# Two-layer transformer block: when alpha's small operations run, and which engine copies the first q1 and v1

## The chip, the cores and the metric

The kernel runs on one core of one Trainium2 chip. The metric is the time of one execution on the device in microseconds (us), the median of several runs. The engines are TensorE (PE in the profile, its weight loads PEld), VectorE (DVE), ScalarE (ACT), GpSimd (POOL) and SyncE (SP), which issues most transfers.

## The reference

There are 8 tiles of 128 tokens by 128 features, x, and as many context rows. Two layers run over them:

```python
x = x + xattn0(layernorm(x), ctx)    # bidirectional: q1,k1,v1 from x; q2,k2,v2 from ctx; 8 heads of 64
    # out1 = softmax(q2 k1' / 8) v1      out2 = softmax(q1 k2' / 8) v2
    # alpha = sigmoid(alpha_attn); out = alpha*out1 + (1-alpha)*out2; out @ Wout + bout
x = x + ffn0(layernorm(x))           # top-1 gate over 8 experts, one shared weight, capacity T/8
x = x + xattn1(layernorm(x), ctx)    # q from x; k, v from ctx; @ Wo + bo
x = x + ffn1(layernorm(x))           # top-1 routing to 8 experts with capacity, relu MLP 128-512-128
```

alpha_attn is one scalar. All inputs are float32.

## The kernel before

Each engine has its own program, written out by hand, and executes it strictly in that order; semaphores (`X_s`, `X_mm`, `X_sb`) join them. The layers run as a software pipeline over the 8 tiles: `step(k, b, c, nxt)` does layer 0's attention of tile k (part A), with b the gate and second attention's start for the tile before, with c the second attention's end for the tile before that. `step(0, ...)` has neither b nor c, `step(1, ...)` has b, and a loop runs the steps after. After the last step comes the routing of all tokens and the expert stage.

Ahead of step 0 the first tile is normalised on VectorE (`stats`, GpSimd's `rstd`, `normed`: tile `xn`), and TensorE turns context and `xn` into bank `t_odd` (`turn_next(1)`), which VectorE copies to `xc_t`. `first_projections` then makes q2 in bank m0 and k1 in bank m1. ScalarE copies q2 (`queries`, line 471), VectorE copies k1 (`copy`, line 633), and step 0's first score matmuls (`scores(q2, k1, d1_mm)`, line 952) wait for both copies.

alpha arrives through a transfer that GpSimd issues (line 355), behind its own two `rstd_n` operations. ScalarE waits for it and takes exp(-alpha) (line 492) ahead of the copy of q2. VectorE waits for that and makes 1+exp, its reciprocal (alpha) and 1-alpha (lines 661 to 665), ahead of the copy of k1. The first reader of the results is `divide(0, d1_exp, ...)` in step 0, which scales the probabilities by alpha.

Within step 0, TensorE's order after the d1 scores is: q1 into m1, v1 into m0, k2 into m1 (waits for q1's copy), the second attention's v into m0 (`vl`, waits for v1's copy), the d2 scores (wait for k2's copy and for both halves of the exps of d1), the turn of the first half of the probabilities, v2, the turn of the second half. ScalarE copies q1 and v1 and then does `exp_half` twice (line 479, four exps and four accumulator reads each). VectorE takes the two halves' minima (`lowest`, line 640), copies k2, divides the first half (lines 650 and 652), and, in `if nxt`, waits for the next tile's `x_in` and does its `stats` (line 622), before `lowest_half(0, d2_mm, ...)`.

The next tile's `x_in` is loaded by `next_tile(1)` on SP, which stands behind all the weights' transfers in SP's program:

```python
sp.wait_ge(n_xn, n)
sp.wait_ge(xb_s, n)
sp.dma_start(x_in[:, :], x[bass.ds(n, 1)]...).then_inc(x_in_s, 16)
```

`keep_awake(bank, times)` (line 999) issues matmuls of 512 bf16 columns whose results nobody reads: six ahead of the first turn, one ahead of `first_projections`.

Of the kernel before, what the change touches and what calls it, by code (L numbers as in the profile page):

```python
# [36 lines left out]
ALU = mybir.AluOpType  # L37
ACT = mybir.ActivationFunctionType
# [10 lines left out]
def two_layers(nc, x, ctx_1024, L0_xattn_Wq1, L0_xattn_Wk1, L0_xattn_Wv1, L0_xattn_Wq2, L0_xattn_Wk2,  # L49
# [12 lines left out]
    SCALE = float(DH) ** -0.5  # L62
# [12 lines left out]
    with ctx:  # L75
# [3 lines left out]
        def sems(names):  # L79
# [6 lines left out]
        m0, m1, s_even, s_odd, t_even, t_odd, o_a, o_b = [  # L86
            ctx.enter_context(nc.psum_tensor(n, [P, 512], F32))
            for n in ("m0", "m1", "s_even", "s_odd", "t_even", "t_odd", "o_a", "o_b")]
        s_bank, t_bank = (s_even, s_odd), (t_even, t_odd)

        def chunks(bank):
            return bank[:, :].rearrange("p (c n) -> p c n", c=C)


        ident = sb("ident", [P, P])
# [25 lines left out]
        alpha = sb("alpha", [P, 4])  # L121

        x_in = sb("x_in", [P, D])
        ctx_in = sb("ctx_in", [P, D])
        stat_n, mv_n, rstd_n = sb("stat_n", [P, 6]), sb("mv_n", [P, 2]), sb("rstd_n", [P, 2])
        xn = sb("xn", [P, D])
# [3 lines left out]
        q1, k1, q2, k2 = [sb(n, [P, C, P]) for n in "q1 k1 q2 k2".split()]  # L130
        v1, v2 = [sb(n, [P, H, DH]) for n in "v1 v2".split()]
# [58 lines left out]
        x_in_s, ctx_in_s, alpha_in, wq2_in, wk1_in, wv1_in, wq1_in, wk2_in, wv2_in, wv_in = sems(  # L190
            "x_in_s ctx_in_s alpha_in wq2_in wk1_in wv1_in wq1_in wk2_in wv2_in wv_in")
        bout_in, small_in, late_a_in, stage_b_in, w1_in, w2_in, b27_in, b27_x_s = sems(
            "bout_in small_in late_a_in stage_b_in w1_in w2_in b27_in b27_x_s")
        const_s, alpha_exp, alpha_s, rw_mm, small_s = sems(
            "const_s alpha_exp alpha_s rw_mm small_s")

        n_mv, n_rstd, n_xn, n_mm, n_sb, xb_s = sems(
            "n_mv n_rstd n_xn n_mm n_sb xb_s")

        q2_mm, q2_sb, k1_mm, k1_sb, v1_mm, v1_sb, q1_mm, q1_sb, k2_mm, k2_sb, v2_mm, v2_sb = sems(  # L200
            "q2_mm q2_sb k1_mm k1_sb v1_mm v1_sb q1_mm q1_sb k2_mm k2_sb v2_mm v2_sb")
# [256 lines left out]
        def _(act):  # L458
# [6 lines left out]
            def out_of_psum(dst, src, mm, done, n):  # L465
                act.wait_ge(mm, n)
                nc.scalar.copy(dst, src).then_inc(done, 1)

            def queries(dst, src, mm, done, n):
                act.wait_ge(mm, n)  # L470
                nc.scalar.activation(dst, src, ACT.Copy, scale=-SCALE).then_inc(done, 1)
# [15 lines left out]
            def by_head(bank):  # L487
                return bank[:, :].rearrange("p (h d) -> p h d", h=H)


            act.wait_ge(alpha_in, 16)
            nc.scalar.activation(alpha[:, 1:2], alpha[:, 0:1], ACT.Exp, scale=-1.0).then_inc(alpha_exp, 1)

            def gate_exp(n):
                act.wait_ge(g_less, n)
# [2 lines left out]
            def step(k, b, c, nxt):  # L498
                nA, nB, nC = k + 1, k, k - 1
                if c:  # L500
                    turned(0, dl_tmm, dl_tsb, nC)
                if b:
                    out_of_psum(h_bt[:, :], o_b[:, 0:P], bt_mm, bt_sb, nB)
                queries(q1[:, :, :], chunks(m1), q1_mm, q1_sb, nA)
                out_of_psum(v1[:, :, :], by_head(m0), v1_mm, v1_sb, nA)
                exp_half(0, d1_low, *before_d1(k, c, d2_tmm, dl_tmm), d1_exp, nA)
                exp_half(1, d1_low, *before_d1(k, c, d2_tmm, dl_tmm), d1_exp, nA)
                if b:
                    gate_exp(nB)
                    act.wait_ge(vl_moved, nB)  # L510
                out_of_psum(vl_next[:, :, :], by_head(m0), vl_mm, vl_sb, nA)
                if c:
                    out_of_psum(att_bt[:, :, :], chunks(o_b), ob_mm, ob_sb, nC)
                exp_half(0, d2_low, d1_tmm, nA, d2_exp, nA)
                turned(0, d1_tmm, d1_tsb, nA)
                if b:
                    out_of_psum(h_2t[:, :], o_b[:, 3 * P:4 * P], b2t_mm, b2t_sb, nB)
                turned(1, d1_tmm, d1_tsb, nA)
                exp_half(1, d2_low, d1_tmm, nA, d2_exp, nA)
                if b:  # L520
                    queries(ql[:, :, :], chunks(m0), ql_mm, ql_sb, nB)
                if c:
                    out_of_psum(h_ct[:, :], o_b[:, 0:P], ct_mm, ct_sb, nC)
                turned(0, d2_tmm, d2_tsb, nA)
                turned(1, d2_tmm, d2_tsb, nA)
                if c:
                    out_of_psum(lg_all[:, bass.ds(k - 2, 1), :].rearrange("p a e -> p (a e)"), o_b[:, P:P + E], cl_mm, cl_s, nC)
                if b:
                    exp_half(0, dl_low, d2_tmm, nA, dl_exp, nB)
                out_of_psum(att_at[:, :, :], chunks(o_a), oa_mm, oa_sb, nA)  # L530
                if b:
                    exp_half(1, dl_low, d2_tmm, nA, dl_exp, nB)

            queries(q2[:, :, :], chunks(m0), q2_mm, q2_sb, 1)
            step(0, False, False, True)
            step(1, True, False, True)
            with act.Fori(2, NT - 1) as k:
# [80 lines left out]
        def _(dve):  # L618
            V = nc.vector
# [11 lines left out]
            def copy(dst, src, mm, done, n):  # L631
                dve.wait_ge(mm, n)
                V.tensor_copy(dst, src).then_inc(done, 1)  # L633
# [23 lines left out]
            stats(x_in[:, :], stat_n, mv_n, n_mv, 1)  # L657
            normed(xn[:, :], x_in[:, :], mv_n, rstd_n, n_rstd, n_xn, 1)
            copy(xc_t[:, :, :], chunks(t_odd)[:, 0:2, :], n_mm, n_sb, 1)
            dve.wait_ge(alpha_exp, 1)  # L660
            V.tensor_scalar(alpha[:, 1:2], alpha[:, 1:2], 1.0, None, ALU.add).then_inc(alpha_s, 1)
            dve.wait_ge(alpha_s, 1)
            V.reciprocal(alpha[:, 2:3], alpha[:, 1:2]).then_inc(alpha_s, 1)
            dve.wait_ge(alpha_s, 2)
            V.tensor_scalar(alpha[:, 3:4], alpha[:, 2:3], -1.0, 1.0, ALU.mult, ALU.add).then_inc(alpha_s, 1)
            copy(k1[:, :, :], chunks(m1), k1_mm, k1_sb, 1)

            dve.wait_ge(rw_mm, 1)
            V.tensor_copy(rw_t[:, :], o_a[:, 0:E]).then_inc(small_s, 1)
# [3 lines left out]
            def turned_odd(tmm, tsb, n):  # L673
                dve.wait_ge(tmm, both(n))
                V.tensor_copy(probs_t[:, 1, :, :], chunks(t_odd)).then_inc(tsb[1], 1)
# [38 lines left out]
            def step(k, b, c, nxt):  # L714
                nA, nB, nC = k + 1, k, k - 1
# [4 lines left out]
                    gate_choice(nB, o_b[:, P:P + D + E])  # L720
                if c:
                    turned_odd(dl_tmm, dl_tsb, nC)
                copy(k2[:, :, :], chunks(m1), k2_mm, k2_sb, nA)
                divide(0, d1_exp, d1_rec, d1_w, nA, alpha[:, 2:3])
                if nxt:
# [207 lines left out]
        def _(pe):  # L933
            mm = nc.tensor.matmul
            turn = nc.tensor.transpose
# [54 lines left out]
            def turn_next(n):  # L990
                pe.wait_ge(ctx_in_s, 16 * n)
                turn(chunks(t_odd)[:, 1, :], ctx_in[:, :], ident[:, :])
                pe.wait_ge(n_xn, n)
                turn(chunks(t_odd)[:, 0, :], xn[:, :], ident[:, :]).then_inc(n_mm, 1)

            def keep_awake(bank, times):

                for _ in range(times):
                    mm(bank[:, :], ones[:, :], ones[:, :].unsqueeze(1).broadcast_to([P, 4, P]), start=True, stop=True)
# [1 line left out]
            pe.wait_ge(const_s, 2)  # L1001
            keep_awake(s_even, 6)
            pe.wait_ge(const_s, 5)
            turn_next(1)

            def loaded(k, at, s, n=16):
                if isinstance(k, int) and k == at:
# [123 lines left out]
                pe.wait_ge(pick_sum_s, n - 1)  # L1131
                mm(out, ones[:, :], pick_sum[:, :], start=False, stop=True).then_inc(loc_mm, 1)

            keep_awake(s_even, 1)
            first_projections()
            pe.wait_ge(small_in, 48)
            turn(o_a[:, 0:E], rw_rows[:, :], ident[0:E, 0:E])
# [281 lines left out]
```

## Time and profile before

| | |
|---|---|
| time, median of 3 runs | 249.36 us (248.93 to 249.87) |
| time of the profiled execution | 250.28 us |
| its span in the profile | 248.5 us |
| busy PE, DVE, ACT, POOL | 223.1, 171.6, 142.7, 76.0 us |
| mean granted TensorE clock | 0.983 |

The profiled execution's time is 1.78 us above its span; that part lies outside the records. Times below are microseconds from the span's start. In a timeline row stand the start, the duration, the engine, the line, the operation with its output and inputs, and in brackets the engine's idle time before it and what ended it. Names lose their numbers in the rows: `wq` is wq1, wq2 or wq, `k` is k1 or k2, `m` is bank m0 or m1. SPq and ACTq rows are issues of transfers.

### The profile page before, as it was taken

To read this page: it belongs to the slowest core of one execution; us is meant where nothing else is said; L and a number is where in the kernel's file an instruction comes from. 1 tells how busy PE (TensorE), PEld (TensorE's weight loads), DVE (VectorE), ACT (ScalarE), POOL (GpSimd) and SP (SyncE) were. 2 spreads that over 40 slices of the span, in tenths; PEclk is the share of its full clock that TensorE was granted. 3 is DMA by queue.
4 is the path that set the end of the run, shared out by engine and by line. 5 is a ranking of instruction groups with operands and counts; after the bars stand their busy time and mean duration, and the time that the engine had idled before them with its cause. 6 is when DMAs were issued, how large, how long until landed. Compare 5 with 4: busy or idle time off the path is not lost.

```text
span 248.5 us, 5959 instructions
## 1 busy us (share of the span) xinstructions
PE 223.1 (90%) x1990; PEld 179.9 (72%) x1990; DVE 171.6 (69%) x519; ACT 142.7 (57%) x575; POOL 76.0 (31%) x171
## 2 busy tenths in 40 slices
PE   5497896999999999999999999999877998899990
PEld 2474784887797798789779878978754577749980
DVE  2227659778977987897898789789655788613340
ACT  2127537667875765877676577867772753005630
POOL 4001025021512442160244216022414401076453
PEclk9959999999999999999999999999999999999998
DMA  5990002003002100300300040000000000064000
GB/s 134 342 267 0 3 26 82 3 3 106 4 22 70 36 21 0 106 0 21 95 11 21 0 106 0 21 1 3 21 3 0 22 3 22 3 169 108 17 30 26
DMA packets 14096, 11.97 MB, mean 48 GB/s; under 512 B 1461, under 2 KB 11496, under 8 KB 14080
## 3 DMA queue, kind: packets, MB, share of 16 engines
q1 hardware_dynamic: 12960, 9.97, 13.2%
q0 software_dynamic: 752, 1.64, 2.4%
q10 hardware_dynamic: 368, 0.16, 0.3%
q8 instruction: 9, 0.15, 0.2%
q14 instruction: 7, 0.06, 0.1%
HBM read 9.73 MB, written 2.15 MB: 48 GB/s over the span
## 4 chain that ended last, share of the span: by engine, by line
PE 44%; issue 18%; DVE 18%; ACT 7%; POOL 6%; DMA 5%; POOLq 0%; DVEq 0%; ACTq 0%
PE m L940 10%; ACT probs L479 4%; PE s_even L952 4%; PE m L944 4%; PE t_odd L958 4%; PE o_a L976 4%; POOL rstd_b L348 3%; PE t_even L1337 3%; DMA alpha<-_L_xattn_alpha_attn_dram 2%; DVE probs L652 2%; DVE low L640 2%; PE m L987 2%; DMA xg<-rows_dram,g_idx 2%; DVE k L633 2%; DVE h_b L629 1%
## 5 line engine op out<-in xcount | busy, mean ns | idle before, releaser
L479 ACT ACTIVATE probs<-s_even,low 128x128 f32<-128x128 f32 x96 | 34.2, 377 | 8.1 <-DVE low L640 8.1
L479 ACT ACTIVATE probs<-s_odd,low 128x128 f32<-128x128 f32 x96 | 34.7, 402 | 0.0
L940 PE MATMUL m<-xc_t,wk 128*128 128x128 f32 x192 | 27.5, 287 | 0.2
L940 PEld LDWEIGHTS m<-xc_t,wk 128*128 128x128 f32 x192 | 23.8, 194 | 4.5 <-issue 2.5
L944 PE MATMUL m<-wv,xc_t 128*128 128x512 f32 x48 | 25.5, 613 | 0.0
L652 DVE SCALAR_TENSOR_TENSOR probs<-probs,alpha,rsum 128x512 f32<-128x512 f32 x32 | 24.3, 760 | 1.1
L952 PE MATMUL s_even<-k,q 64*128 64x128 f32 x128 | 19.3, 293 | 6.2 <-DVE k L633 3.2
L479 ACT ACTIVATION_READ_ACCUMULATOR probs<-s_odd,low 128x1 f32 x96 | 23.1, 241 | 0.0
L952 PEld LDWEIGHTS s_even<-k,q 64*128 64x128 f32 x128 | 16.2, 196 | 9.3 <-issue 5.1
L479 ACT ACTIVATION_READ_ACCUMULATOR probs<-s_even,low 128x1 f32 x96 | 20.6, 215 | 0.0
L940 PE MATMUL m<-xc_t,wq 128*128 128x128 f32 x128 | 19.1, 295 | 0.3 <-DVE xc_t L633 0.3
L952 PE MATMUL s_odd<-k,q 64*128 64x128 f32 x128 | 19.4, 294 | 0.0
L640 DVE TENSOR_REDUCE low<-s_even 128x4 f32<-128x512 f32 x24 | 16.1, 672 | 3.4 <-PE s_odd L952 3.4
L976 PE MATMUL o_a<-probs_t,v 128*64 128x128 f32 x256 | 17.5, 279 | 0.7 <-ACT probs_t L485 0.7
L485 ACT COPY probs_t<-t_even 128x512 f32<-128x512 f32 x24 | 14.2, 592 | 6.8 <-PE t_even L958 6.8
L346 POOL TENSOR_TENSOR rstd_b<-mv_b,eps_col 128x1 f32<-128x1 f32 x8 | 1.5, 192 | 53.7 <-DVE mv_b L625 53.7
L940 PEld LDWEIGHTS m<-xc_t,wq 128*128 128x128 f32 x128 | 16.3, 200 | 1.8 <-DVE xc_t L633 0.7
L958 PE MATMUL t_odd<-ident,probs 128*128 128x128 f32 x96 | 14.8, 276 | 2.3 <-DVE probs L652 1.6
L640 DVE TENSOR_REDUCE low<-s_odd 128x4 f32<-128x512 f32 x24 | 16.3, 678 | 0.0
L952 PEld LDWEIGHTS s_odd<-k,q 64*128 64x128 f32 x128 | 16.2, 196 | 0.0
L976 PEld LDWEIGHTS o_a<-probs_t,v 128*64 128x64 f32 x256 | 13.7, 136 | 2.9 <-issue 1.2
L958 PE MATMUL t_even<-ident,probs 128*128 128x128 f32 x96 | 15.0, 279 | 0.1
(258 smaller groups left out, 543.8 us busy)
## 6 DMA issues: line engine op xcount, KB each, us to landing
w<-in_L_ffn_W_dram SPq DMA_DIRECT2D x16, 256.0 KB, 3.0
rows_dram<-rows_all SPq DMA_DIRECT2D x8, 128.0 KB, 1.7
wq<-in_L_xattn_Wq_dram SPq DMA_DIRECT2D x3, 256.0 KB, 5.3
wk<-in_L_xattn_Wk_dram SPq DMA_DIRECT2D x3, 256.0 KB, 6.0
wv<-in_L_xattn_Wv_dram SPq DMA_DIRECT2D x3, 256.0 KB, 6.5
x_in<-in_x_dram SPq DMA_DIRECT2D x8, 64.0 KB, 1.8
out_dram<-acc SPq DMA_DIRECT2D x2, 256.0 KB, 2.4
ctx_in<-in_ctx_dram SPq DMA_DIRECT2D x7, 64.0 KB, 2.0
```

The source lines that it names most:

```text
L348: nc.gpsimd.tensor_tensor(r[:, 1:2], r[:, 0:1], minus_half[:, :], ALU.pow).then_inc(r_s, 1)
L479: last = nc.scalar.activation(probs[:, par, c, :], chunks(s_bank[par])[:, c, :], ACT.Exp, bias=low[:, par, c:c + 1], scale=-1.0, accum_out ...
L485: nc.scalar.copy(probs_t[:, par, :, :], chunks(t_bank[par])).then_inc(tsb[par], 1)
L633: V.tensor_copy(dst, src).then_inc(done, 1)
L640: V.tensor_reduce(low[:, par, :], chunks(s_bank[par]), AX.X, ALU.min).then_inc(low_s, 1)
L652: V.scalar_tensor_tensor(out=probs[:, par, :, :], in0=probs[:, par, :, :], scalar=by, in1=rsum[:, par, :].unsqueeze(2).broadcast_to([P, C, ...
L940: last = mm(chunks(bank)[:, c, :], w[:, c * P:(c + 1) * P], src, start=True, stop=True)
L944: mm(bank[:, :], src, w[:, :], start=True, stop=True).then_inc(done, 1)
L952: last = mm(chunks(s_bank[par])[:, c, :], q[rows, c, :], kk[rows, c, :], start=True, stop=True)
L958: last = turn(chunks(t_bank[par])[:, c, :], probs[:, par, c, :], ident[:, :])
L976: last = mm(chunks(bank)[par * DH:(par + 1) * DH, c, :], v[:, 2 * c + par, :], probs_t[:, par, c, :], start=(fresh and c == 0), stop=(done ...
L1337: last = mm(t_even[:, 0:CAP1], w2[:, e, c, :], hid[:, e % 2, c, :], start=(c == 0), stop=(c == FC - 1))
```

## The change

ScalarE takes exp(-alpha) after the copy of q2. VectorE does alpha's three small operations after the copy of k1. In step 0 alone (`if not b`), the copies of q1 and v1 move from ScalarE to VectorE, behind the two minima and ahead of the copy of k2. TensorE gets two dummy matmuls between the turns of the context and of `xn`, and three instead of one ahead of the first projections.

```diff
@@ scalar
-            act.wait_ge(alpha_in, 16)
-            nc.scalar.activation(alpha[:, 1:2], alpha[:, 0:1], ACT.Exp, scale=-1.0).then_inc(alpha_exp, 1)
...
-                queries(q1[:, :, :], chunks(m1), q1_mm, q1_sb, nA)
-                out_of_psum(v1[:, :, :], by_head(m0), v1_mm, v1_sb, nA)
+                if b:
+                    queries(q1[:, :, :], chunks(m1), q1_mm, q1_sb, nA)
+                    out_of_psum(v1[:, :, :], by_head(m0), v1_mm, v1_sb, nA)
...
             queries(q2[:, :, :], chunks(m0), q2_mm, q2_sb, 1)
+            act.wait_ge(alpha_in, 16)
+            nc.scalar.activation(alpha[:, 1:2], alpha[:, 0:1], ACT.Exp, scale=-1.0).then_inc(alpha_exp, 1)
@@ vector
             copy(xc_t[:, :, :], chunks(t_odd)[:, 0:2, :], n_mm, n_sb, 1)
+            copy(k1[:, :, :], chunks(m1), k1_mm, k1_sb, 1)
             dve.wait_ge(alpha_exp, 1)
             V.tensor_scalar(alpha[:, 1:2], alpha[:, 1:2], 1.0, None, ALU.add).then_inc(alpha_s, 1)
...
-            copy(k1[:, :, :], chunks(m1), k1_mm, k1_sb, 1)
...
+                if not b:
+                    dve.wait_ge(q1_mm, nA)
+                    V.tensor_scalar(q1[:, :, :], chunks(m1), -SCALE, None, ALU.mult).then_inc(q1_sb, 1)
+                    copy(v1[:, :, :], by_head(m0), v1_mm, v1_sb, nA)
                 copy(k2[:, :, :], chunks(m1), k2_mm, k2_sb, nA)
@@ tensor
             keep_awake(s_even, 6)
             pe.wait_ge(const_s, 5)
-            turn_next(1)
+            pe.wait_ge(ctx_in_s, 16)
+            turn(chunks(t_odd)[:, 1, :], ctx_in[:, :], ident[:, :])
+            keep_awake(s_even, 2)
+            pe.wait_ge(n_xn, 1)
+            turn(chunks(t_odd)[:, 0, :], xn[:, :], ident[:, :]).then_inc(n_mm, 1)
...
-            keep_awake(s_even, 1)
+            keep_awake(s_even, 3)
             first_projections()
```

## Rows read from the trace of the kernel before

**Rows 1.** The page: engines' shares of the chain that ended last.

```profile
PE 44%; issue 18%; DVE 18%; ACT 7%; POOL 6%; DMA 5%; POOLq 0%; DVEq 0%; ACTq 0%
```

**Rows 2.** Waits of the first 40 us: total, times, longest.

```profile
ACT alpha L492 <- DMA alpha<-_L_xattn_alpha_attn_dram: 5.8, 1, 5.8
```

**Rows 3.** Timeline, 4.5 to 12 us: alpha, the first projections and their copies.

```profile
4.53 0.76 POOL L355 DMA_DIRECT2D alpha<-_L_xattn_alpha_attn_dram  x1
...
5.17 0.33 PE L994 MATMUL t_odd<-ident,xn 128*128 128x128 f32 x1 [1.01 <-DVE xn L629]
...
6.02 1.16 PE L940 MATMUL m<-xc_t,wq 128*128 128x128 f32 x8 [0.30 <-DVE xc_t L633]
...
7.13 1.16 PE L940 MATMUL m<-xc_t,wk 128*128 128x128 f32 x8
...
10.21 0.20 ACT L492 ACTIVATE alpha<-alpha 128x1 f32<-128x1 f32 x1 [5.84 <-DMA alpha<-_L_xattn_alpha_attn_dram]
10.32 0.58 ACT L471 ACTIVATE q<-m 128x512 f32<-128x512 f32 x1
...
10.83 0.15 DVE L665 TENSOR_SCALAR alpha<-alpha 128x1 f32<-128x1 f32 x1
10.90 0.68 DVE L633 COPY k<-m 128x512 f32<-128x512 f32 x1
...
11.67 0.15 DVE L671 COPY b_t<-o_a 128x8 f32<-128x8 f32 x1
...
11.73 0.55 PE L952 MATMUL s_even<-k,q 64*128 64x128 f32 x1 [3.16 <-DVE k L633]
```

**Rows 4.** Timeline, 13.7 to 22.3 us: step 0 up to the second scores' minimum.

```profile
13.74 2.07 PE L940 MATMUL m<-xc_t,wq 128*128 128x128 f32 x8
13.92 0.69 DVE L640 TENSOR_REDUCE low<-s_even 128x4 f32<-128x512 f32 x1 [2.10 <-PE s_odd L952]
14.53 0.68 DVE L640 TENSOR_REDUCE low<-s_odd 128x4 f32<-128x512 f32 x1
...
17.56 0.59 ACT L467 COPY v<-m 128x512 f32<-128x512 f32 x1 [1.11 <-PE m L944]
18.04 0.37 ACT L479 ACTIVATE probs<-s_even,low 128x128 f32<-128x128 f32 x1
...
18.59 1.02 PE L944 MATMUL m<-wv,xc_t 128*128 128x512 f32 x2
...
18.79 0.69 DVE L633 COPY k<-m 128x512 f32<-128x512 f32 x1 [3.58 <-PE m L940]
...
19.80 0.75 DVE L652 SCALAR_TENSOR_TENSOR probs<-probs,alpha,rsum 128x512 f32<-128x512 f32 x1
...
20.47 0.29 DVE L622 BATCH_NORM_STATS2 stat_n<-x_in 128x6 f32<-128x128 f32 x1
...
20.86 0.17 DVE L625 BATCH_NORM_AGGREGATE mv_n<-stat_n 128x2 f32<-128x6 f32 x1
...
21.09 0.34 PE L952 MATMUL s_even<-k,q 64*128 64x128 f32 x1 [1.48 <-ACT probs L479]
...
22.29 0.69 DVE L640 TENSOR_REDUCE low<-s_even 128x4 f32<-128x512 f32 x1 [1.26 <-PE s_odd L952]
```

**Rows 5.** The line that loads the next x_in, up to 24 us: issue and landing.

```profile
L301 SPq DMA_DIRECT2D x_in<-in_x_dram x1: 717/717/717, 12.4 to 12.4; - x1
...
DMA to landing us min/median/max: 4.9/4.9/4.9
```

**Rows 6.** Stretches of 1 us; the last three columns: granted clock, DMA share, GB/s.

```profile
11.00:12.00 1.00, 0.27 (x2) 0.30 (x4) 0.83 (x4) 0.00 (x0) 0.00 (x0) 0.64 0.96 285
...
17.00:18.00 1.00, 1.00 (x5) 0.69 (x4) 0.00 (x0) 0.44 (x1) 0.00 (x0) 0.50 0.80 231
```

**Rows 7.** Dummy matmuls: six at the start (timeline).

```profile
1.21 2.74 PE L999 MATMUL s_even<-ones 128*128 128x512 bf16 x6 [1.21 <-POOL eps_col L338]
```

**Rows 8.** Dummy matmuls: two in the expert stage (the chain in order of time).

```profile
223.07 0.43 PE t_even L999 x2
```

## The prediction

> **What bounds the kernel now.** The page comes first: the chain that ended last is PE 44%, DVE 18%, issue 18%, and no engine holds it alone [rows 1]. The steps are a fixed dance of engines, and the change touches only the first 22 us. So the question is how much earlier the whole rest starts. I need one event after which nothing in the kernel depends on the time of day: the first minimum of the second scores in step 0 (`lowest_half(0, d2_mm, ...)`), at 22.29 [rows 4]. After it every operation of step 0 and of the later steps is released by other engines' work, so a shift of this row should be a shift of the end.
>
> The list of waits of the first 40 us is next. In it stands one wait of ScalarE of 5.8 us for alpha's transfer [rows 2]. The timeline shows what stands behind it: alpha is issued at 4.53 and used at 10.21, while q2's projection is complete at 6.02+1.16=7.18 and k1's at 7.13+1.16=8.29 [rows 3]. Both copies wait for a scalar that they don't need, and TensorE sits idle 3.16 us before the scores at 11.73 [rows 3].
>
> Two more things are to be seen. The granted clock, read in stretches of 1 us, drops to 0.64 between 11 and 12 and is still 0.50, that is 1.2 GHz, between 17 and 18 [rows 6]: after the idle time of 3.16 us TensorE works at half speed. q1's projection takes 2.07 there against 1.16 for the same eight matmuls at 6.02 [rows 3, 4]. And ScalarE, which has the first minimum at 13.92+0.69=14.61, starts its exps only at 18.04, because the copy of v1 stands ahead and waits for the slow v1 matmuls (17.56, after 1.11 idle) [rows 4].
>
> **Part 1: q2 and k1 no longer wait for alpha.** The q2 copy runs at 7.2 to 7.8 (0.58), the k1 copy at 8.3 to 9.0 (0.68). In the trace the scores start 0.15 after k1's copy ends (10.90+0.68 to 11.73) [rows 3]. So they start at 9.15, 2.6 us earlier. What moves with it: ScalarE has nothing else to do until 10.21, so alpha's exp stays at 10.21 to 10.41. VectorE waits for it with its three operations, whose end stays at 10.83+0.15=10.98 [rows 3]. Behind them stand three small copies (in the trace the last ends at 11.67+0.15=11.82, 0.24 after k1's copy) [rows 3] and both minima. This new wait costs: the first d1 scores would be ready at 9.15+1.20=10.35 (1.20 from the scores' start at 21.09 to the minimum at 22.29, at full clock [rows 4]), but VectorE is free at 11.2. The minima run 11.2 to 11.9 and 11.8 to 12.5 (they start 0.61 apart, 0.69 each [rows 4]).
>
> **Part 2: the clock stays up.** TensorE's idle time of 3.16 began at 11.73-3.16=8.57 [rows 3] and becomes about 0.6 (to 9.15). I take the projections at 1.16 and 1.02 rather than at 2.07 [rows 3, 4]: q1 is complete at about 11.4, v1 at 12.3.
>
> **Part 3: VectorE copies q1 and v1.** The PSUM copy of 128x512 takes 0.69 on VectorE and 0.59 on ScalarE [rows 4], so 0.2 us more engine time for two. It pays because ScalarE goes straight to the exps when the first minimum is there, at 11.9 instead of 18.04. VectorE: q1 12.4 to 13.1, v1 13.0 to 13.7. k2's projection waits for q1's copy: 13.2 to 14.4; k2's copy 14.4 to 15.1. The second attention's v follows on TensorE, 14.3 to 15.3 (1.02 [rows 4]). The exps: scores d2 started 3.05 after the first exp (18.04 to 21.09 [rows 4]), which would allow 14.95. k2's copy and v allow 15.2 to 15.3. So the d2 scores start at about 15.2 instead of 21.09 and are complete at 16.4.
>
> **Part 4: what is late next.** VectorE's order puts a divide and the next tile's `stats` ahead of the d2 minimum. The divide follows k2's copy (15.2 to 15.9, 0.75 [rows 4]). But `x_in` is issued at 12.4 and takes 4.9 to land, at 17.3 [rows 5]. Before, that was hidden with 3.2 us to spare (stats at 20.47 [rows 4]); now VectorE stands still for 1.4 us, and the d2 minimum behind it. SP's queue isn't changed and its wait (`xn`, `xb`) was met long before, so 17.3 stays. From the start of stats to the end of its last operation are 20.86+0.17-20.47=0.56 [rows 4]. The d2 minimum starts at 17.3+0.56=17.87. In the trace it was 22.29.
>
> The Trainium skill, "DMA: Bandwidth & Descriptors", section "Anatomy of one DMA — SWDGE (gpsimd) path", fits 2.0 us plus size over 436 GB/s to one such transfer. By that fit alpha (0.5 KB) would land at 6.5, ahead of q2's projection, and part 1 would be worth nothing; the row has ScalarE released at 10.21, so the trace disagrees, with 285 GB/s under way [rows 3, 6]. Carried over to `x_in` (64 KB, issued by SP) the same fit would make 2.15 us and a landing at 14.5, an estimate from that page and rival A below by another road; the row says 4.9 [rows 5].
>
> **Part 5: the dummies.** Six at the start take 2.74, so some 0.42 apart at the low clock; at full clock two take 0.43 on the chain [rows 7, 8]. The six end at 1.21+2.74=3.95; the context's turn and two more dummies after it (about 0.2 and 0.84 at the low clock) end near 5.0, and `xn`'s turn starts at 5.17 anyway, released by VectorE [rows 3]. The three ahead of the projections end at about 5.34+3 x 0.215=5.98 at full clock, against the first projection's 6.02 [rows 3]. Cost nothing; at the low clock they end at 6.6 and q2 and k1 come 0.6 late. That is covered by VectorE, which is bound to alpha until 11.2 while the scores would come at 10.35+0.6. A gain isn't excluded (the clock surer at 6 us), but the projections already run at 1.16.
>
> **Sum.** 22.29-17.87=4.4 us earlier, and rigidly so to the end. The profiled execution's 250.28 (span 248.5) becomes 245.9; it lies 0.9 above the median, and for the median I get 249.36-4.4=244.9. Note how little most terms matter: d2's scores (16.4) and the divide (15.9) both have over 1.4 us to spare under `x_in`. The sum rests on one landing.
>
> **Rival A: `x_in` isn't late.** If it lands before 15.8, for instance because the burst of weights moves faster without the profiler, the d2 minimum starts at the later of 16.4 (scores) and 15.85+0.56=16.4. The gain is 5.9: 243.5. For it: every number of this burst is a matter of load. Against: 4.9 in the row [rows 5].
>
> **Rival B: the clock falls all the same.** If it drops at 11.3 as before [rows 6], v1 ends at 13.1, k2's projection at 15.3, v at 17.2, and the scores (some 2.0 at low clock, 11.73 to 13.74 [rows 3, 4]) at 19.0. The gain is 3.3: 246.1. Against: TensorE's longest idle time up to there is 0.9 us.
>
> **Rival C, the other side: a pause later costs the clock.** After v2's projection at about 18.0 TensorE must wait for the second divide (0.8 after the minimum, then 0.75) until 19.5: 1.5 us idle, caused by the wait for `x_in`. An idle time of 1.48 before 21.09 left the clock alone [rows 4]. If it does fall, each projection or score set costs 0.9 more where TensorE sets the pace. Five of them lose the 4.4 us; from seven on, some 12 us at half clock, the kernel is slower by over 0.5%: 251.
>
> **Rival D: the change gives nothing.** A late alpha can't do it: both kernels wait for it, the new one with more in hand. It would need `x_in` at 21.8 or later, or a later wait on a transfer that takes the shift back; the late transfers of the steps are issued by semaphores of the steps themselves and move with them. 249.4.
>
> **How the numbers follow.** The forecast 0.63 (own range 244.3 to 245.6), rival A 0.13, B 0.13, a part of the gain lost somewhere later (gain 1.5 to 3) 0.05, D 0.03, C 0.03. The range 243.2 to 246.5 holds A, the forecast and B. What a measurement of this kernel can tell from no change is 0.5%, 1.25 us. Faster by more: 0.63+0.13+0.13+0.05=0.94. Within: 0.03. Slower: 0.03.
>
> **What the new profile should show.** The copies of q2 at 7.2 and k1 at 8.3, before alpha's exp, which stays at 10.2; the scores at 9.15; alpha's last operation at 10.98 and the first minimum at 11.2; the first exp at 11.9; granted clock 1.00 from 11 to 18; VectorE idle about 1.4 us before `stats`, released by the transfer of `x_in` at 17.3; the d2 minimum at 17.9 and everything after it 4.4 us earlier than its old row, in step 1 too. The prediction is wrong if `x_in` is not the releaser there, if the clock is 0.50 anywhere between 11 and 22, or if the shift shrinks after step 0.

## The result and the profile after

| | before | changed |
|---|---|---|
| median of 20 runs | 249.91 us (247.82 to 251.27) | 247.50 us (245.86 to 249.29) |
| ratio to before | | 0.9924, 95% interval 0.9898 to 0.9951 |
| profiled execution, its span | 250.28, 248.5 us | 246.56, 244.8 us |

Faster, by 1.9 us by the ratio and 2.4 by the medians, where 4.4 was forecast and the range ended at 246.5. The ratios leave out the executions that took over 1.5% longer than the fastest of the same kernel; the medians count all of them.

The profiled pair tells another story than the medians: its spans are 3.7 us apart. The page of the changed kernel, the engines' shares of its chain:

```profile
PE 45%; DVE 17%; issue 17%; POOL 6%; ACT 6%; SPq 4%; DMA 2%; POOLq 0%; DVEq 0%; ACTq 0%
```

Against [rows 1] SP's issues have come in with 4%: the chain now runs through the transfer of `x_in`. The timeline of the changed kernel, 7 to 18.5 us, answers to [rows 3] and [rows 4]:

```profile
7.42 0.60 ACT L471 ACTIVATE q<-m 128x512 f32<-128x512 f32 x1 [3.06 <-PE m L946]
...
8.31 0.69 DVE L634 COPY k<-m 128x512 f32<-128x512 f32 x1 [2.31 <-PE m L946]
...
9.15 0.34 PE L958 MATMUL s_even<-k,q 64*128 64x128 f32 x1 [0.59 <-DVE k L634]
...
10.25 0.20 ACT L535 ACTIVATE alpha<-alpha 128x1 f32<-128x1 f32 x1 [2.24 <-DMA alpha<-_L_xattn_alpha_attn_dram]
...
10.87 0.15 DVE L668 TENSOR_SCALAR alpha<-alpha 128x1 f32<-128x1 f32 x1
...
11.19 0.68 DVE L641 TENSOR_REDUCE low<-s_even 128x4 f32<-128x512 f32 x1
...
11.90 0.37 ACT L479 ACTIVATE probs<-s_even,low 128x128 f32<-128x128 f32 x1 [1.45 <-DVE low L641]
...
14.38 0.69 DVE L634 COPY k<-m 128x512 f32<-128x512 f32 x1 [0.72 <-PE m L946]
...
15.13 0.37 PE L958 MATMUL s_even<-k,q 64*128 64x128 f32 x1
...
17.73 0.29 DVE L623 BATCH_NORM_STATS2 stat_n<-x_in 128x6 f32<-128x128 f32 x1 [1.79 <-DMA x_in<-in_x_dram]
...
18.22 0.66 DVE L641 TENSOR_REDUCE low<-s_even 128x4 f32<-128x512 f32 x1
```

Read it against the forecast's list: scores at 9.15 (9.15), first minimum 11.19 (11.2), first exp 11.90 (11.9), k2's copy 14.38 (14.4), d2 scores 15.13 (15.2), then VectorE idle for 1.79, released by `x_in` (1.4 forecast, landing 17.3), and the d2 minimum at 18.22 (17.87). Against 22.29 [rows 4] that is 4.07 earlier. The landing, line L301 of the changed kernel up to 24 us, answers to [rows 5]:

```profile
L301 SPq DMA_DIRECT2D x_in<-in_x_dram x1: 1030/1030/1030, 12.5 to 12.5; - x1
...
DMA to landing us min/median/max: 5.2/5.2/5.2
```

Stretches of the changed kernel (granted clock, DMA share and GB/s at the end), answering to [rows 6], with one of the ranking stage:

```profile
11.00:12.00 1.00, 1.00 (x6) 0.43 (x4) 1.00 (x6) 0.10 (x1) 0.00 (x0) 1.00 0.99 305
17.00:18.00 1.00, 0.74 (x2) 0.00 (x0) 0.27 (x1) 0.00 (x0) 0.00 (x0) 1.00 0.99 320
210.00:214.00 4.00, 4.00 (x53) 3.62 (x53) 1.90 (x10) 0.00 (x0) 1.15 (x1) 0.59 0.16 49
```

The half-clock stretch between 11 and 18 is gone, and there is one at 210.8 to 214.2 that the trace of before doesn't have. The shift up to there is rigid: the write of `g_idx` (the list of rows that the experts gather, the end of the ranking) stands at 215.73 in before and 211.59 here, 4.14 apart; the first `y_rows` (an expert's output) behind it at 229.27 and 225.53, 3.74 apart, so the late stretch cost 0.4.

So each step in this one trace is as forecast, and yet the median moved by little more than half. The experiments ask what the other executions of both kernels look like. "Late dummies" below are five more `keep_awake` matmuls in the ranking stage; d2 minimum is the start of `lowest_half(0, d2_mm, ...)`. The runs e1 to e4, e5 to e8, e9 to e11 and f1 to f4 are four sets, each on a chip of its own, and each ratio is to executions of before on the same chip. In every trace the clock also falls in the last 1.5 to 3.5 us, behind the last matmul; this costs nothing and is left out below.

### The profile page after: what moved, and what is told of

It reads as the page before. It is cut to its first block, busy times and chain, and to the rows that moved or that the text cites. A ratio compares the mean times of both kernels' runs of the same rounds, so it can differ in the third digit from the quotient of the medians.

```text
span 244.8 us, 5967 instructions
## 1 busy us (share of the span) xinstructions
PE 222.4 (91%) x1994; PEld 179.6 (73%) x1994; DVE 172.6 (71%) x521; ACT 141.6 (58%) x573; POOL 75.8 (31%) x171
## 4 chain that ended last, share of the span: by engine, by line
PE 45%; DVE 17%; issue 17%; POOL 6%; ACT 6%; SPq 4%; DMA 2%; POOLq 0%; DVEq 0%; ACTq 0%
PE m L946 10%; PE t_odd L964 4%; PE o_a L982 4%; ACT probs L479 3%; PE s_even L958 3%; PE m L950 3%; POOL rstd_b L348 3%; PE t_even L1347 3%; DVE probs L653 2%; DMA x_in<-in_x_dram 2%; PE m L993 2%; DVE low L641 2%; PE s_odd L1181 2%; PE t_even L1005 2%; DVE h_b L630 1%
## 5 line engine op out<-in xcount | busy, mean ns | idle before, releaser
L946 PEld LDWEIGHTS m<-xc_t,wk 128*128 128x128 f32 x192 | 23.2, 191 | 5.1 <-issue 3.2
L950 PE MATMUL m<-wv,xc_t 128*128 128x512 f32 x48 | 24.6, 594 | 0.0
L958 PE MATMUL s_even<-k,q 64*128 64x128 f32 x128 | 18.4, 284 | 2.1 <-ACT probs L479 1.5
L958 PEld LDWEIGHTS s_even<-k,q 64*128 64x128 f32 x128 | 15.4, 187 | 5.2 <-issue 3.5
L958 PE MATMUL s_odd<-k,q 64*128 64x128 f32 x128 | 18.5, 285 | 0.0
L946 PE MATMUL m<-xc_t,wq 128*128 128x128 f32 x128 | 18.2, 285 | 0.0
L946 PEld LDWEIGHTS m<-xc_t,wq 128*128 128x128 f32 x128 | 15.5, 191 | 1.3 <-DVE xc_t L634 0.3
L964 PEld LDWEIGHTS t_odd<-ident,probs 128*128 128x128 f32 x96 | 10.7, 141 | 7.6 <-DVE probs L653 3.5
L982 PEld LDWEIGHTS o_a<-probs_t,v 128*64 128x64 f32 x256 | 13.7, 136 | 2.9 <-issue 1.2
L958 PEld LDWEIGHTS s_odd<-k,q 64*128 64x128 f32 x128 | 15.4, 187 | 0.0
```

What stands on the lines that cost most here:

```text
L946: last = mm(chunks(bank)[:, c, :], w[:, c * P:(c + 1) * P], src, start=True, stop=True)
L950: mm(bank[:, :], src, w[:, :], start=True, stop=True).then_inc(done, 1)
L958: last = mm(chunks(s_bank[par])[:, c, :], q[rows, c, :], kk[rows, c, :], start=True, stop=True)
L964: last = turn(chunks(t_bank[par])[:, c, :], probs[:, par, c, :], ident[:, :])
L982: last = mm(chunks(bank)[par * DH:(par + 1) * DH, c, :], v[:, 2 * c + par, :], probs_t[:, par, c, :], start=(fresh and c == 0), stop=(done ...
```

## Experiments

**e1_before: before once more.** No edit.

> The kernel before once more, with the granted clock and the span of each execution. The profiled pair shifted by 4.1 us rigidly, but the medians of 20 differ by 2.4. Theory 1 (early clock): the half-clock stretch from 11.3 to 18.1 us is there in only a part of the executions of before; where it isn't, the d2 minimum comes at about 19.6 instead of 22.3, so spans of this kernel spread over 2.7 us, with clocks of 0.983 and, about 0.014 higher, 0.997. Theory 2 (late clock): the early stretch is always there, and executions differ by stretches of half clock elsewhere. Then every mean clock is at or below 0.983, and this profile shows the fall at 11 to 12 us again. Theory 3 (landing): x_in lands at another time in each execution, and neither clock nor span of before shows it.

Median 249.31, 0.9991 (0.9947 to 1.0036). Its profile has an early half-clock stretch too, but from 7.4 to 17.7 us (counted from the stretches of 1 us, as all such times below), d2 minimum 22.11, and a second one at 215.6 to 219.1. The mean clocks of its twelve timed executions reach 0.993, above theory 2's bound of 0.983; those at 0.993 took 247.0 and 247.2 us. So executions without the early stretch exist, as theory 1 wants, and theory 2 in its strict form falls. The late stretch shows that late ones occur in this kernel as well.

**e2_after: the changed kernel once more.** No edit.

> The changed kernel once more. Theory 2: clocks run from 0.976 to 0.993 and the span falls with the clock, from some 247.4 to 244.1; where this profile has a clock under 0.986, a stretch of half clock lies somewhere after 22 us, and the shift of 4.1 against the old row times ends there. Theory 1: the clock of this kernel is of no matter, and its span stays within 1 us. Theory 3: the start of the second stats (x_in) moves by over 1 us against 17.7.

Median 247.64, 0.9942 (0.9905 to 0.9978). d2 minimum at 18.06, `x_in` used at 17.57 (theory 3 gets no support). A half-clock stretch lies at 189.3 to 192.8 and lengthens the way from the d2 minimum to `g_idx` to 194.5 us where it is 193.4 in before and in the first trace of the changed kernel: 1.1 us. The clocks lie between 0.969 and 0.990, but the time doesn't follow them closely (246.90 at 0.979, 247.54 at 0.990). Theory 1's spread of under 1 us for this kernel is wrong: the times run from 246.72 to 250.56.

**e3_alpha: the move of alpha alone.**

```diff
-            act.wait_ge(alpha_in, 16)
-            nc.scalar.activation(alpha[:, 1:2], ...).then_inc(alpha_exp, 1)
...
             queries(q2[:, :, :], chunks(m0), q2_mm, q2_sb, 1)
+            act.wait_ge(alpha_in, 16)
+            nc.scalar.activation(alpha[:, 1:2], ...).then_inc(alpha_exp, 1)
@@ vector: copy(k1...) ahead of alpha's three operations, as in the change
```

> Before with alpha's small operations moved alone; ScalarE keeps q1 and v1, one dummy as before. Theory of the prediction: scores at 9.1, clock stays up, q1 at 11.4 and v1's copy at about 12.4 to 13.0, exps from 12.9, d2 scores from 16.0, x_in at 17.7 is the bound again: within 0.3 us of the changed kernel in span, 4 us under a before with the early stretch. Theory 1 of the shortfall: its gain over the median of before is 2 us, as the changed kernel's. Rival: without the VectorE copies the exps come much later and half of the gain is missing.

Median 247.12, 0.9938 (0.9903 to 0.9973): the whole of the change's gain without the copies on VectorE and without dummies. `x_in` was used at 18.23 after VectorE had stood 2.66 us, d2 minimum 18.72, 0.5 behind the changed kernel's, and `x_in` was used 0.5 later too. The rival, that the gain needs the copies on VectorE, falls.

**e4_qv: the copies of q1 and v1 alone.**

```diff
-                queries(q1...); out_of_psum(v1...)          # ScalarE
+                if b: queries(q1...); out_of_psum(v1...)
@@ vector, ahead of copy(k2...)
+                if not b: V.tensor_scalar(q1..., -SCALE, ...); copy(v1...)
```

> Before with the copies of q1 and v1 of step 0 on VectorE alone; alpha's operations stay ahead of q2 and k1. Theory of the prediction: scores still at 11.7 at half clock, q1 done 15.8, its copy 16.5, k2's projection (half clock) ends at 18.3, and the d2 minimum comes at about 21.0 instead of 22.3: 1 to 1.5 us under before. If the early stretch is missing: scores done 12.9, first minimum 13.0, exps from 13.7, d2 scores at 17, x_in binds at 18.2: as the changed kernel.

Median 247.83, 0.9936 (0.9898 to 0.9974). Its trace happened to be one without the early fall: scores at 11.54, first minimum 12.81, k2's copy 16.01, then again `x_in`:

```profile
18.61 0.29 DVE L623 BATCH_NORM_STATS2 stat_n<-x_in 128x6 f32<-128x128 f32 x1 [1.04 <-DMA x_in<-in_x_dram]
19.09 0.66 DVE L641 TENSOR_REDUCE low<-s_even 128x4 f32<-128x512 f32 x1
```

Either half of the change runs into the same landing, so their gains don't add. This trace is only 0.3 us ahead of one of before without the early fall (19.41, f1_before_late below), and no trace of this kernel has the fall, so where its gain of 1.6 us comes from is not shown. This trace also has a dear late stretch, 211.6 to 218.5: from `g_idx` at 212.51 to the first `y_rows` at 228.09 are 15.6 us, against 13.5 in before (215.73 to 229.27).

**e5_awake: twelve dummies in before's idle time.**

```diff
             turn(o_a[:, 128:128 + E], b2_rows[:, :], ident[0:E, 0:E]).then_inc(rw_mm, 1)
+            keep_awake(s_even, 12)
```

> Before with twelve dummy matmuls between the small turns and step 0's first scores, in TensorE's idle time of 3.1 us: nothing else moves. It isolates the clock. Theory 1 (early clock, now: before has an early half-clock stretch in some executions and not in others): with the clock held up, the scores start at 11.7 as before, the d2 minimum comes at 19.3 to 19.8 instead of 22.2, the profile has no clock of 0.50 before 25 us, and the median comes 1 to 1.5 us below that of before, about half of what the whole change brings. The fastest executions stay where the fastest of before are (247.1), since those never had the stretch. Rival: if the median does not move, the early stretch is rare in executions of before, and the spread comes from later stretches alone; the change's 2 us then are all earlier copies.

In the profile the expectation holds nearly: no early stretch, d2 minimum 19.99, 2.3 before the old one. But the median rose: 250.59, 1.005 (1.0003 to 1.0096), with four executions at 247.9 to 248.9, one at 249.9 and seven at 250.2 to 251.4. The same trace shows what I take for the cause, and no run shows it directly. q2's projection took 2.08 us at 5.98, the length of half clock, though the granted clock is recorded as 1.00 from the start:

```profile
5.98 2.08 PE L940 MATMUL m<-xc_t,wq 128*128 128x128 f32 x8
...
9.42 2.76 PE L999 MATMUL s_even<-ones 128*128 128x512 bf16 x12
...
19.99 0.69 DVE L640 TENSOR_REDUCE low<-s_even 128x4 f32<-128x512 f32 x1 [1.26 <-PE s_odd L952]
```

Twelve dummies take 2.76 at full clock; at the 0.42 each of [rows 7] they would take 5.1 and hold the scores back by over 2 us in an execution whose clock rises later. Four of the seven above 250 have a mean clock of 0.990, above the 0.983 of the first trace of before with its early stretch, so in these a recorded one isn't the cause, and a half clock recorded as full may be. No trace of this kernel caught such an execution; in f4_awake6 below the dummies start only at 10.16, behind two projections at half clock, and twelve from there would end at 12.9 (10.16+2.76) even at full clock, over 1 us behind the 11.7 of the scores.

**e6_xearly: the changed kernel with the next `x_in` issued earlier.**

```diff
             sp.dma_start(we_wg[:, D:D + E], L0_ffn_Wg).then_inc(stage_b_in, 16)
+            sp.wait_ge(n_xn, 1)
+            sp.wait_ge(xb_s, 1)
+            sp.dma_start(x_in[:, :], x[1]).then_inc(x_in_s, 16)
...          (and next_tile(1) no longer loads it)
```

> The changed kernel with the next tile's x_in issued by SP right after Wg, at about 7.8 instead of 12.5 us. It isolates the landing. Theory: x_in lands at 13 to 14, VectorE doesn't stand still ahead of the second stats, the d2 minimum starts at 16.3 (bound by the d2 scores) instead of 18.1, and every execution is 1.8 us shorter: about 245.7 against 247.5 for the changed kernel, 0.985 of before. Rival: the transfers of bo_b, wq, wo and what follows slip by as much and something of step 1 waits for them, and less than 0.5 us is left.

Median 244.84, 0.9838 (0.9793 to 0.9883). The timeline of VectorE has no wait ahead of the second stats:

```profile
15.31 0.29 DVE L627 BATCH_NORM_STATS2 stat_n<-x_in 128x6 f32<-128x128 f32 x1
15.80 0.69 DVE L645 TENSOR_REDUCE low<-s_even 128x4 f32<-128x512 f32 x1
```

The d2 minimum is 2.4 before the changed kernel's and its median 2.7 lower than 247.50 (0.9838 against 0.9924: 2.1). The landing was the bound, and no later transfer took the gain back. The profiled execution was the slowest of the eight, 247.90: it has two late half-clock stretches, 186.4 to 193.2 and 210.3 to 217.1, while seven lie between 244.07 and 246.08.

**e7_nodummy: the changed kernel without its dummies.**

```diff
-            keep_awake(s_even, 2)
...
-            keep_awake(s_even, 3)
+            keep_awake(s_even, 1)
```

> The changed kernel with the dummies of before (one instead of three ahead of the projections, none between the turns). Theory: they are worth nothing, since alpha and x_in bound the stretch up to 18 us: span and d2 minimum (18.1) as the changed kernel's within 0.3 us, median within 0.3%. Rival: without them the clock is at half speed for some of the first 12 us in more executions, and the median is 0.5 us or more higher.

Median 247.20, 0.9926 (0.9887 to 0.9964): the dummies bring nothing that shows in the time. The profile fell on an execution with half clock from 7.7 to 14.6, behind 1.55 us in which TensorE idled for `wq`'s transfer; the first minimum came at 13.31, k2's copy at 17.00, and the d2 minimum at 18.96. Of 2.1 to 2.6 us of lateness the slack ahead of `x_in` takes up all but 0.7, so the expected 18.1 was missed by more than the 0.3 allowed. It is also the one trace of rival B, a fall of the clock in the changed kernel, and at the size given there: 22.29-18.96=3.3 earlier.

**e8_late: the changed kernel with late dummies.**

```diff
+            keep_awake(m0, 2)
             pe.wait_ge(f_prob, 2)
...
+            keep_awake(m0, 1)
             pe.wait_ge(f_pick, 2)
...
+            keep_awake(m0, 2)
             pe.wait_ge(ahead_s, NT + 1)
```

> The changed kernel with five more dummy matmuls, into a free bank, where TensorE waits in the ranking of tokens between 204 and 209 us. Theory 2 (late clock: part of the spread of both kernels, of up to 3 us, is half clock from 211 to 218 or 189 to 193): fewer executions have a clock under 0.98 and the median is up to 1 us lower, the fastest unchanged at 246. Rival: each dummy on the path costs 0.2 us and the stretches come as often; then 0 to 0.6 us higher.

Median 246.27, 0.9898 (0.9857 to 0.9939), and all eight executions lie within 245.7 to 247.1. No clock under 0.98, no late stretch; from d2 minimum to `g_idx` 193.4 as ever, so the five cost nothing. Its expectation holds: the fastest is at 245.73 and the median 1.2 below 247.50.

**e9_before_late: before with late dummies.** The edit of e8_late on before.

> Before with the same five late dummies as e8_late, so that the half-clock stretches of the ranking stage fall away in both. The pair e9_before_late to e8_late (246.27) is the change's gain free of them. Theory 2a: late stretches come as often in before as in the changed kernel and cost both about 1.2 us; then this is at 248.3 to 248.7, 1.2 below before, and the gain stays 2.0 to 2.4. Theory 2b: the change itself makes them more frequent; then this is near before's 249.7 (the late dummies bring nothing) and the change's gain free of them is 3.4, near the forecast. In either, the early clock still splits the executions: best 247.3 to 247.5 without, about 249.5 with an early stretch.

Median 250.04, 1.0011 (0.9976 to 1.0046), by its number theory 2b; f1_before_late below repeats it with another outcome. The trace has the early stretch, 7.5 to 17.8, and is otherwise clean. Its stretches, and the timeline's rows of the dummy ahead of q2's projection, that projection, q1's and the d2 minimum:

```profile
11.00:12.00 1.00, 0.59 (x5) 0.62 (x7) 0.51 (x4) 0.00 (x0) 0.00 (x0) 0.50 0.81 257
17.00:18.00 1.00, 1.00 (x7) 1.00 (x6) 0.00 (x0) 0.76 (x3) 0.00 (x0) 0.61 0.97 314
...
214.00:218.00 4.00, 4.00 (x60) 3.15 (x60) 2.38 (x10) 0.00 (x0) 1.15 (x1) 1.00 0.21 63
```
```profile
5.28 0.38 PE L999 MATMUL s_even<-ones 128*128 128x512 bf16 x1
6.83 1.42 PE L940 MATMUL m<-xc_t,wq 128*128 128x128 f32 x8 [1.18 <-DMA wq<-in_L_xattn_Wq_dram]
...
13.42 2.07 PE L940 MATMUL m<-xc_t,wq 128*128 128x128 f32 x8
...
21.97 0.69 DVE L640 TENSOR_REDUCE low<-s_even 128x4 f32<-128x512 f32 x1 [1.26 <-PE s_odd L952]
```

**e10_before_late_awake6: the same with six early dummies.** `keep_awake(s_even, 6)` where e5_awake had twelve.

> The kernel of e9_before_late with six dummies in TensorE's 3 us of idle time ahead of step 0's scores: 1.3 us at full clock, 2.6 at half, so they fit in either (the twelve of e5_awake took 5.1 us at half clock where the clock hadn't risen yet, which I hold for the reason why its median rose). Early-clock theory: the d2 minimum comes at 19.5 to 20 in nearly all executions, median 0.5 to 1 us below e9_before_late, and what is left to e8_late, 1.3 to 1.7 us, is the change's part without any clock. Rival: the same time as e9_before_late; then the early fall is not what splits before's executions, or six don't prevent it.

Median 248.25, 0.9924 (0.9890 to 0.9957). d2 minimum 19.36. With six dummies in before's idle time beside the late ones, and not one copy moved, the median is 1.8 below e9_before_late's on the same chip, and none of nine executions is above 249.3 where eight of twelve were. The changed kernel with the late dummies (0.9898) is still faster.

**e11_both: the changed kernel with the early `x_in` and late dummies.** The edits of e6_xearly and e8_late.

> The changed kernel with the early x_in of e6_xearly and the late dummies of e8_late. If the two are independent their gains add: 1.2 us below e6_xearly's 244.84 and 1.8 below e8_late's 246.27 (its landing wait), 243.6 to 244.5, 0.977 of before. Rival: with step 0 earlier the late stretches fall at other places that the five dummies don't cover; then no better than e6_xearly.

Median 245.49, 0.9816 (0.9775 to 0.9856), six executions from 244.2 to 246.8. Not clearly better than e6_xearly (0.9838), so whether the two add is open. Both are faster than either kernel of the case.

The last four have one set of runs of before beside them (median 249.44).

**f1_before_late: the kernel of e9_before_late again.**

> Before with the five late dummies, on one chip with the changed kernel, the changed kernel with them, and before with six early dummies: a square of two by two. Theory 2a (late stretches cost both kernels alike): 0.995 of before. Theory 2b (only the changed kernel suffers from them): 1.000 of before, as e9_before_late gave (1.0011).

**f2_after: the changed kernel again.**

> The changed kernel as it is, the second corner. Both theories: 0.992 to 0.994 of before, 247.5, with executions spread over 3 us.

**f3_after_late: the kernel of e8_late again.**

> The changed kernel with the five late dummies, the third corner. Theory: 0.990 of before or under, 246.3, spread over 1.5 us, no half-clock stretch after 180 us. Theory 2a: the step from f1_before_late to this is the same 0.9924 as from before to the changed kernel. Theory 2b: it is 0.988 to 0.989, since the changed kernel alone gets rid of a loss. If this one is not below f2_after by 0.2% or more, the late stretches are not where the forecast's missing part went.

**f4_awake6: before with six early dummies alone.**

> Before with the six early dummies alone. Early-clock theory: most of the change's gain is the clock between 8 and 18 us, so this alone comes to 0.994 to 0.996 of before without moving any copy; its d2 minimum at 19.4 to 20.0. If late stretches are more frequent once the early one is gone (theory 2b), this stays above e10_before_late_awake6's 0.9924 by about 0.004. Rival: no difference to before; then e10's gain came from the pair of edits together and the early clock doesn't explain the spread.

| | median | ratio to before, interval | d2 minimum | half clock in its trace |
|---|---|---|---|---|
| f1_before_late | 247.53 | 0.9944, 0.9906 to 0.9983 | 19.41 | none |
| f2_after | 247.04 | 0.9917, 0.9884 to 0.9950 | 18.33 | none |
| f3_after_late | 246.59 | 0.9892, 0.9839 to 0.9944 | 18.46 | 21.7 to 25.1 |
| f4_awake6 | 248.49 | 0.9954, 0.9916 to 0.9992 | 19.51 | 211.7 to 218.6 |

f1_before_late's trace is the one the argument lacked: before's own schedule, with no half clock recorded ahead of its last matmul (238.58). The same stretches and rows, against those of e9_before_late, the same kernel:

```profile
11.00:12.00 1.00, 0.48 (x8) 0.51 (x10) 0.62 (x4) 0.00 (x0) 0.00 (x0) 1.00 1.06 298
17.00:18.00 1.00, 0.00 (x0) 0.00 (x0) 0.96 (x4) 1.00 (x8) 0.00 (x0) 1.00 0.66 198
...
214.00:218.00 4.00, 3.91 (x22) 1.95 (x21) 0.69 (x1) 0.18 (x1) 3.15 (x3) 1.00 0.67 174
```
```profile
5.39 0.63 PE L999 MATMUL s_even<-ones 128*128 128x512 bf16 x1
6.32 2.05 PE L940 MATMUL m<-xc_t,wq 128*128 128x128 f32 x8 [0.29 <-DMA wq<-in_L_xattn_Wq_dram]
...
12.62 1.16 PE L940 MATMUL m<-xc_t,wq 128*128 128x128 f32 x8
...
19.41 0.69 DVE L640 TENSOR_REDUCE low<-s_even 128x4 f32<-128x512 f32 x1 [1.26 <-PE s_odd L952]
```

In both TensorE had idled before the scores (1.04 just ahead of them, behind the small turns), and the scores began at 11.4 and 11.5. In e9 the clock is half there, in f1 full. The d2 minima are 2.56 apart, the spans (248.4 and 245.9) 2.5. The faster execution is the one with the slower start. In f1 the dummy took 0.63 and each matmul of both projections 0.42 or more, half clock, so its clock rose only after them, at 10 us or later, and was up when the scores began. In e9 the dummy took 0.38 as in the first trace of before, so the clock was up at 5.3 already; TensorE then idled 1.18 for `wq`'s transfer, and within the projection the matmuls went from 0.27 to 0.42 each, with the recorded fall at 7.5. The fall thus came ahead of the idle time before the scores. In the first trace of before the projection ran at 1.16 and the clock fell at 11.3, behind the 3.16. The slow start costs nothing, since alpha holds the scores anyway.

The ten traces with one dummy ahead of the projections sort by that dummy. Where it took 0.38, the clock fell at 11.3 (before) or, behind 1.18 to 1.55 of idle time for `wq`, at 7.4 to 7.7 (e1, e9, e7); it stayed up in e3_alpha, with no idle time over 0.6 until the scores. Where it took 0.63 or 0.64 (e4, e5, e10, f1, f4), no early fall came, though TensorE idled 1.16 ahead of q2's projection in e4 and 1.04 ahead of the scores in f1. All three traces with early dummies are of this second sort. So do f1 and e4 without them, and six matmuls issued after 9 us can't have prevented a fall at 7.5. That the early dummies help is therefore shown by the times alone, not how.

f1's median gain (0.9944) against e9's 1.0011 for the same kernel is first a warning: the share of executions with the early stretch differs from set to set. The 24 executions of the two fall into groups: 8 at 247.1 to 247.7 (mean clock 0.988 to 0.994), 6 between (0.986 to 0.991), 10 at 249.6 to 250.6. Of these ten, eight have 0.975 to 0.984, as the early stretch gives it; 249.57 has 0.992 and 250.13 has 0.995, too high for such a stretch, and their lateness is not explained. The 14 of the changed kernel with late dummies all lie at 245.7 to 247.1. On late stretches, theory 2a is nearer: pooled over the sets of e1 to f4, every execution counted, before has a median of 249.57 (121 executions; 249.65 with the 20 of the result) and 248.72 with late dummies (24), the changed kernel 247.39 (44, with the 20 of the result) and 246.49 (14). Both gain 0.9, and the change is worth 2.2 with or without them. In this set alone the step from f1_before_late to f3_after_late is 0.9948 (0.9924 was theory 2a's) and f3's own ratio falls where theory 2b had it. The intervals of the single ratios overlap, so that the two losses are equal isn't shown, only that the pooled gain is hardly larger without the late stretches.

In f4_awake6 three executions (250.10, 250.49 and 251.28) have spans of 247.4 to 247.7 only; their times are 2.4 to 3.9 above their spans where the others mostly have 1.8, so this part of its median has nothing to do with the schedule that the trace shows.

f3_after_late showed something else. Its TensorE stood still for 2.6 us behind the wait for `x_in`, and the clock fell after it. The row that ends the idle time, and two stretches:

```profile
20.05 0.66 PE L964 MATMUL t_odd<-ident,probs 128*128 128x128 f32 x4 [2.64 <-DVE probs L653]
```
```profile
21.00:22.00 1.00, 1.00 (x10) 0.96 (x9) 0.96 (x4) 1.00 (x5) 0.00 (x0) 0.84 0.00 0
22.00:25.00 3.00, 3.00 (x22) 2.38 (x21) 2.18 (x5) 1.03 (x6) 0.00 (x0) 0.50 0.02 5
```

In the other four traces of the changed kernel the same idle time was 2.06 to 2.34, and the clock stayed up. From d2 minimum to x1 (the first attention's sum, 29.64) are 11.18 us there, in f2_after (28.89) 10.56: 3.4 us of half clock cost 0.6 us.

## Why the prediction was wrong

**Part 1, q2 and k1 without alpha: right.** Scores 2.58 earlier (11.73 to 9.15), VectorE's alpha operations until 11.02 (10.98), first minimum at 11.19. e3_alpha shows that this part alone has the change's gain.

**Part 2, the clock stays up: right for the changed kernel, in all five traces up to 21 us, and the step that failed for before.** "I take the projections at 1.16 and 1.02 rather than at 2.07" was put to the change's credit, through the row 22.29, as if every execution of before had the half-clock stretch of the profiled one. It hasn't. One kernel, e9_before_late and f1_before_late, has its d2 minimum at 21.97 with it and at 19.41 without. Against 18.2 (the mean over the traces of after, e2_after, f2_after, e8_late and f3_after_late: 18.22, 18.06, 18.33, 17.88, 18.46) the change is worth 3.8 to 4.1 in an execution of the first kind and 1.2 in one of the second. The fastest runs say the same without any trace: 247.01 for before (e1_before), 245.86 for the changed kernel. The median gain of 2.2 to 2.4 fits a mix of the two; the mix itself was not counted, since only one execution of each run has a trace. Six dummies that move no copy bring 0.9954 alone (f4_awake6, against 0.9917 for the change in the same set), and 0.9924 beside the late ones against 1.0011 without (e10 against e9), so half of the gain or more can be had without moving anything.

The likeliest time was thus too low by a term of about 2.6 us that should have had a chance on it. The sum would have been 22.29 or 19.4, minus 17.9: 4.4 or 1.5 earlier, 244.9 or 247.9. The step stands in the sum where 4.4, the shift of the profiled execution, is taken off the median of 249.36, too. For an execution like the profiled one the sum gave 250.28-4.4=245.9, and the profiled one of the changed kernel took 246.56: 0.35 more by the landing, 0.4 more by its late stretch. No rival was about before's own spread; rival B let the clock fall in the changed kernel, and none let it stay up in the old one. The measured 247.50 lies outside the range.

**Part 3, the copies on VectorE: right in time (exps at 11.90), worth nothing measurable beside part 1 (0.9942 against e3_alpha's 0.9938).** VectorE was ready for `x_in` at 17.73-1.79=15.94 in the changed kernel and at 18.23-2.66=15.57 in e3_alpha, which has ScalarE copy. With the clock up and the scores at 9.15 and 9.44 the copies weren't in anybody's way, and both kernels wait for the transfer.

**Part 4, `x_in` late next: right, slightly under-sized.** It was used at 17.4 to 18.0 in five traces of the changed kernel instead of 17.3, so 0.3 us of the forecast goes there. e6_xearly takes the landing away and gains 2.1 more, as rival A's 16.4 has it (15.80). The Trainium skill's fit of 2.0 us and size over 436 GB/s ("DMA: Bandwidth & Descriptors", "Anatomy of one DMA — SWDGE (gpsimd) path") stays far off in this burst: alpha, issued at 4.42, released ScalarE at 10.25, and `x_in` took 5.2.

**Part 5, the dummies at nothing: right in the median** (e7_nodummy, 0.9926). Its one trace had an early fall behind 1.55 of idle time, which none of the five with the dummies had; how often that happens is open.

**"Rigidly so to the end": right for the order of work, wrong as a statement on the time.** From d2 minimum to `g_idx` are 193.4 us in every trace without half clock in between. But stretches at 186 to 219 us came in eight of the eleven traces without late dummies and in none of the six with them, and cost 0.4 to 2.2 each. They hit both kernels.

**Rival C** occurred in f3_after_late by its very mechanism, with 2.64 of idle time where 1.5 was forecast, at 0.6 us, far under the 12 us of half clock that it would need to turn the sign.

Open is what makes the clock rise before 5 us in one execution and after 8 in another, which goes with whether it falls again before the scores, how often it does (the sets differ, and so do their chips), what holds up the two long executions with a mean clock of 0.992 and 0.995, and by what road six early dummies help.

## What to carry to other kernels

A profile is one execution. Before the time of a row is used as the baseline of a sum, ask whether a half-clock stretch ahead of it must be there every time: here it came behind 1.2 to 3.2 us of idle time in some executions and not in others, so the case without it needed its own chance and its own sum. A late transfer that was hidden with 3 us to spare is the bound as soon as the work ahead of it gets 4 us faster, so its issue belongs in the same change: here that one move was worth as much as the change itself. Six dummy matmuls, which fit into the idle time even at half clock, brought about half of the change's gain alone (0.9954 against 0.9917 on one chip); twelve made it slower.

## What the runs showed of the hardware

- The same kernel ran with a granted clock of 0.50 or 1.00 from 11.5 us to 17.8 (e9_before_late, f1_before_late), 2.5 us of span apart, with the same 1.04 us of idle time ahead of the scores. It had idled 1.18 and 0.29 ahead of q2's projection, and had been at full clock there in the slower execution, at half in the faster.
- The early fall came at 7.4 to 7.7 (behind 1.18 to 1.55 us of idle time, e1, e7, e9), at 11.3 (behind 3.16, before) or not at all; a fall at 21.7 followed 2.64 us (f3_after_late), and 2.06 to 2.34 us at the same place left the clock up (four traces).
- The granted clock is recorded as 1.00 from the start of a trace, also where eight projection matmuls take 2.05 to 2.08 us (e4, e5, e10, f1, f4) instead of 1.16: up to its first change the column says nothing, and the durations have to be read.
- With five dummy matmuls in the ranking stage (in e8_late pairs of 0.59 us and one of 0.38) none of six traces has a half-clock stretch there; eight of eleven without have one of 3 to 7 us. The way from d2 minimum to `g_idx` stayed at 193.4.
